# A decoder block with six local-attention layers: four pipeline stages in place of three, feed-forward last, scores and values issued in halves

## What was changed

- A turn issues stage 1 of unit i, stage 2 of i-1, stage 3 of i-2 and the feed-forward part (`hidden`, GELU, `gate`, `ffn_out`, `layer_out`) of i-3. There are 51 turns in place of 50.
- `scores` and `values` are issued in halves of 64 small matmuls, with other work between most halves.
- `xs_hi` and `xs_lo` have two buffers each. `x_lo(i + 1)` is the last work of a turn on DVE, `x_hi(i + 1)` is on ACT after the copy of the turned chunk 0.
- `ln_back` of unit i-2 is the last work of a turn on PE. On POOL `ln_rstd` comes last, and the normalisations of i-1 alternate with the sums of i.
- The first values of unit i-1 end its turn on PE, and their normalisation and turning are in the next turn.
- All three hidden chunks use bank E, each after the gate of the one before. W_o is loaded on its own, earlier.

```diff
-    xh = sb("xs_hi", [P, T], F32R)
-    xl = sb("xs_lo", [P, T], F32R)
+    xh = [sb(f"xs_hi{p}", [P, T], F32R) for p in range(2)]
+    xl = [sb(f"xs_lo{p}", [P, T], F32R) for p in range(2)]
...
-        for i in range(n + 2):
+        for i in range(n + 3):
             l, j = divmod(i, B)
-            on = (i < n, 1 <= i <= n, 2 <= i)
...
+            def load_wo(l):
+
+                sp.wait_ge(wo_done.sem, wo_done.at(l * B, 0))
+                sp.dma_start(wo[:, :, :], wo_d[l].rearrange("(g p) n -> p g n", p=P)).then_inc(odma.sem, 16)
...
+                for j in range(B):
+                    u = l * B + j
+                    if j == 2:
+                        load_wo(l)
+                    spread_v(u, u % 2, 0)
+                    if j == 2:
+                        load_ffn(l)
+                        if l + 1 < L:
+                            load_first_chunks(l + 1)
+                            load_scales(l + 1)
+                    spread_v(u, u % 2, 1)
...
+                for f in range(4):
+                    if s2:
+                        norm(i - 1, 4 + f)
+                    if s1:
                         add(i, f)
+                if s1:
...
+                if s3:
+                    ln_rstd(i - 2)
...
-            def x_hi(u, j, layer0):
-                if not layer0:
-                    act.wait_ge(fin.sem, fin.at(u - B, 2))
-                act.wait_ge(proj.sem, proj.at(u, 0))
-                nc.scalar.activation(xh[:, :], XT[:, j, 0:T], ACT.Copy).then_inc(xs_hi.sem, 1)
+            def x_hi(u):
+                j = u % B
+                act.wait_ge(fin.sem, fin.at(u - B, 2))
+                act.wait_ge(proj.sem, proj.at(u - 1, 0))
...
-            def scores(u, p, t):
-                pe.wait_ge(kept.sem, kept.at(u, 4 * (t + 1)))
-                pe.wait_ge(shifted.sem, shifted.at(u, 2 * t))
-                for a in range(2):
-                    nc.tensor.matmul(A[a][:, :], identb[:, :], maskb[:, t, :].unsqueeze(1).broadcast_to([P, G, DH]),
-                                     start=True, stop=False, skip_group_check=True)
-                for g in range(G):
+            def scores(u, p, t, half):
+                if half == 0:
+                    pe.wait_ge(kept.sem, kept.at(u, 4 * (t + 1)))
+                    pe.wait_ge(shifted.sem, shifted.at(u, 2 * t))
+                    for a in range(2):
+                        nc.tensor.matmul(A[a][:, :], identb[:, :], maskb[:, t, :].unsqueeze(1).broadcast_to([P, G, DH]),
+                                         start=True, stop=False, skip_group_check=True)
...
+                    pe.wait_ge(hact.sem, hact.at(u, k))
+                nc.tensor.matmul(E[0:m, 0:T], w1[:, o:o + m], xnT[:, :], start=True, stop=True)
+                nc.tensor.matmul(E[0:m, T:2 * T], w1[:, FI + o:FI + o + m], xnT[:, :], start=True, stop=True).then_inc(hid.sem, 1)
...
+            def body(i, j, p, on, new, ffn):
+                s1, s2, s3, s4 = on
+                a, b, c, q = i - 1, i - 2, i - 3, 1 - p
                 if s1:
                     project(i, 0, new)
                 if s2:
                     turn_qk(a, 3)
+                if s4:
+                    hidden(c, 0)
+                if s3:
+                    turn_o(b, 0, 0)
+                    turn_o(b, 0, 1)
                 if s1:
                     project(i, 1, new)
+                if s2:
+                    scores(a, q, 0, 0)
+                if s1:
+                    project(i, 2, new)
+                if s2:
+                    scores(a, q, 0, 1)
+                if s4:
+                    hidden(c, 1)
                 if s3:
                     turn_p(b, 1, 0)
                     turn_p(b, 1, 1)
-                if s2:
-                    scores(a, q, 0)
-                if s1:
-                    project(i, 2, new)
-                if s3:
-                    values(b, p, 1)
                 if s1:
                     project(i, 3, new)
                 if s2:
                     turn_qk(a, 4)
                 if s1:
                     project(i, 4, new)
+                if s3:
+                    values(b, p, 1, 0)
+                if s4:
+                    hidden(c, 2)
+                if s1:
+                    project(i, 5, new)
+                if s3:
+                    values(b, p, 1, 1)
+                if s2:
+                    turn_qk(a, 5)
+                if s1:
+                    project(i, 6, new)
+                if s2:
+                    turn_qk(a, 6)
+                if s4:
+                    ffn_out(c)
+                if s1:
+                    project(i, 7, new)
+                if s2:
+                    turn_qk(a, 7)
                 if s3:
                     turn_o(b, 1, 0)
                     turn_o(b, 1, 1)
-                if s2:
-                    turn_qk(a, 5)
-                if s1:
-                    project(i, 5, new)
+                if s1:
+                    project(i, 8, new)
+                if s2:
+                    scores(a, q, 1, 0)
+                    turn_p(a, 0, 0)
+                    turn_p(a, 0, 1)
                 if s3:
                     out_proj(b, p, ffn)
                 if s1:
-                    project(i, 6, new)
-                if s2:
-                    turn_qk(a, 6)
-                    turn_p(a, 0, 0)
+                    project(i, 9, new)
+                if s2:
+                    scores(a, q, 1, 1)
                 if s3:
                     ln_tokens(b)
-                if s2:
-                    turn_p(a, 0, 1)
-                    turn_qk(a, 7)
-                if s1:
-                    project(i, 7, new)
-                if s2:
-                    scores(a, q, 1)
-                if s3:
-                    ln_back(b)
-                if s1:
-                    project(i, 8, new)
-                if s2:
-                    values(a, q, 0)
-                if s3:
-                    hidden(b, 0, None)
-                    hidden(b, 1, a if s2 else b)
-                if s1:
-                    project(i, 9, new)
-                if s2:
-                    turn_o(a, 0, 0)
-                    turn_o(a, 0, 1)
-                if s3:
-                    hidden(b, 2, None)
-                if s1:
-                    turn_qk(i, 0, b if s3 else None)
+                if s1:
+                    turn_qk(i, 0)
                     project(i, 10, new)
+                if s2:
+                    values(a, q, 0, 0)
+                if s1:
                     turn_qk(i, 1)
                     project(i, 11, new)
-                if s3:
-                    ffn_out(b)
+                if s2:
+                    values(a, q, 0, 1)
                 if s1:
                     turn_qk(i, 2)
+                if s3:
+                    ln_back(b, ffn)
...
+            def body(i, j, p, on, new, ffn):
+                s1, s2, s3, s4 = on
+                a, b, c, q = i - 1, i - 2, i - 3, 1 - p
+                if i == 0:
+                    x_lo(0)
+                if s3:
+                    normalise(b, 0, 0)
+                    normalise(b, 0, 1)
+                if s1:
                     rotate(i, 0)
+                if s4:
+                    gate(c, 0)
+                if s1:
                     rotate(i, 1)
                 if new is not None:
-                    for c in range(STAGE, NCH):
-                        split_chunk(new, c)
+                    for k in range(STAGE, NCH):
+                        split_chunk(new, k)
+                if s3:
+                    row_sum(b, 1)
+                if s1:
+                    rotate(i, 2)
                 if s2:
                     row_max(a, 0, 0)
                     row_max(a, 0, 1)
                     take_max(a, 0, 0)
                     take_max(a, 0, 1)
                 if s1:
-                    rotate(i, 2)
+                    rotate(i, 3)
+                if s4:
+                    gate(c, 1)
                 if s3:
                     normalise(b, 1, 0)
                     normalise(b, 1, 1)
-                if s1:
-                    rotate(i, 3)
+                if s4:
+                    gate(c, 2)
+                if s1:
+                    rotate(i, 6)
                 if s2:
                     row_sum(a, 0)
-                if s3:
-                    add_attention(b, jb)
+                if s4:
+                    layer_out(c, c % B)
+                if s1:
+                    rotate(i, 7)
+                    rotate(i, 8)
+                if s3:
+                    add_attention(b, b % B)
+                if s1:
+                    rotate(i, 9)
+                if s3:
                     ln_stats(b)
-                if s1:
-                    rotate(i, 6)
-                if s3:
-                    ln_scale(b)
                 if s2:
                     row_max(a, 1, 0)
...
+                if s3:
+                    ln_scale(b)
```

(176 more changed lines are left out.)

42 lines of the change are left out of this document (5 added, 37 removed).

## What the kernel has to compute

```python
def attn_layer(x, Wqkv, qs, ksc, Wo):      # 16 heads of 64, windows of 32 tokens
    q, k, v = split(x @ Wqkv)              # 128 -> 3 * 1024
    q, k = l2norm(q) * qs, l2norm(k) * ksc
    q = q * cos * scale + rotate_half(q) * sin * scale
    k = k * cos / scale + rotate_half(k) * sin / scale
    attn = softmax(mask(q @ k.T * 8))      # each window sees itself and the one before
    return (attn @ v) @ Wo
def ffn_layer(x, g, bln, W1, b1, W2, b2):
    a, gate = split((layernorm(x) * g + bln) @ W1 + b1)   # 2 * 341
    return a * gelu(gate) @ W2 + b2
for i in range(6):
    x = attn_layer(shift_tokens(x), Wqkv[i], q_scale[i], k_scale[i], Wo[i]) + x
    x = ffn_layer(shift_tokens(x), ln_g[i], ln_b[i], W1[i], b1[i], W2[i], b2[i]) + x
return x
```

## Baseline

| | before |
|---|---|
| median of 3 runs | 2306.39 us |
| profiled execution, its own time | 2308.77 us |
| its span | 2307.0 us |
| granted TensorE clock, mean | 0.933 |
| PE busy | 1876.6 us (81%) |
| DVE busy | 1670.9 us (72%) |
| POOL busy | 1317.4 us (57%) |
| ACT busy | 1236.3 us (54%) |

### Its profile

The page is one execution under the profiler, slowest core; times in us unless marked ns, Lnnn a source line. Parts: engine busy times, 40 slices in busy tenths (PEclk is TensorE's granted clock), DMA queues, the critical chain, the costliest instruction groups (busy, mean ns, idle before and its releaser), DMA issues. The chain is left out here.

```text
span 2307.0 us, 80517 instructions
## 1 busy us (share of the span) xinstructions
PE 1876.6 (81%) x32778; PEld 1421.9 (62%) x32778; DVE 1670.9 (72%) x3371; ACT 1236.3 (54%) x2229; POOL 1317.4 (57%) x2356
## 2 busy tenths in 40 slices
PE   2257787488988889888888979888888888988886
PEld 1124455256776677766666767677666776776764
DVE  4455565568787778777778777877787787778773
ACT  1203554246665556665566655665665566656562
POOL 0000000476776677776677777777676777777760
PEclk9657888689999999999999999999899999999997
DMA  1001000232222232222322223222222222232220
GB/s 28 10 0 28 15 14 0 53 90 58 63 57 55 53 96 59 58 62 51 92 58 53 55 60 92 56 55 57 59 71 76 56 57 56 57 77 56 60 55 19
DMA packets 121209, 122.69 MB, mean 53 GB/s; under 512 B 54342, under 2 KB 70932, under 8 KB 120852
## 3 DMA queue, kind: packets, MB, share of 16 engines
q1 hardware_dynamic: 120852, 117.67, 20.5%
HBM read 22.14 MB, written 1.05 MB: 10 GB/s over the span
## 5 line engine op out<-in xcount | busy, mean ns | idle before, releaser
L373 POOL TENSOR_TENSOR rotated<-times_cos,times_sin 128x512 f32<-128x512 f32 x384 | 491.1, 1284 | 298.3 <-DVE times_sin L797 297.2
L454 ACT ACTIVATE squares<-bank 128x512 f32<-128x512 f32 x384 | 229.5, 598 | 415.6 <-PE bank L589 404.5
L381 POOL TENSOR_TENSOR rotated<-rotated,inv_norm 128x512 f32<-128x512 f32 x384 | 388.4, 1043 | 3.9
L587 PE MATMUL bank<-w_hi,xs_hi 128*128 128x512 f32 x576 | 298.1, 518 | 99.5 <-DVE xs_lo L783 78.8
L794 DVE TENSOR_TENSOR times_cos<-bank,rotary_tables 128x512 f32<-128x512 f32 x384 | 261.5, 681 | 114.8 <-ACT squares L454 90.8
L797 DVE TENSOR_TENSOR times_sin<-bank,rotary_tables 128x512 f32<-128x512 f32 x384 | 261.4, 681 | 0.0
L799 DVE TENSOR_REDUCE sum_squares<-squares 128x8 f32<-128x512 f32 x384 | 259.5, 676 | 0.0
L640 PE MATMUL bank<-v_windows,probT 64*32 64x64 f32 x12288 | 168.4, 225 | 101.2 <-issue 100.3
L598 PE MATMUL bank<-ident,rotated 128*128 128x128 f32 x1536 | 240.6, 281 | 4.8 <-ACT kT L472 0.8
L339 POOL MEMSET three_halves<- 128x32 f32 x1 | 0.1, 126 | 420.9 <-POOLq L1241 420.9
L589 PE MATMUL bank<-w_hi,xs_lo 128*128 128x512 f32 x576 | 235.1, 408 | 0.0
(11 more groups left out here) (235 smaller groups left out, 3809.4 us busy)
## 6 DMA issues: line engine op xcount, KB each, us to landing
v_windows<-v_tokens SPq DMA_DIRECT2D x1440, 64.0 KB
w_stage<-in_Wqkv_dram SPq DMA_DIRECT2D x36, 256.0 KB, 3.6
w_o<-in_Wo_dram SPq DMA_DIRECT2D x6, 512.0 KB
ctx_tok<-in_ctx_dram SPq DMA_DIRECT2D x8, 256.0 KB, 2.8
w<-in_W_dram SPq DMA_DIRECT2D x6, 341.0 KB
x_tok<-in_x_dram SPq DMA_DIRECT2D x8, 128.0 KB, 2.8
mask_rows<-in_mask_dram SPq DMA_DIRECT2D x8, 128.0 KB, 3.0
out_dram<-y_tok SPq DMA_DIRECT2D x8, 128.0 KB, 1.8
```

The source lines that it names most:

```text
L373: nc.gpsimd.tensor_tensor(U[:, f // 4, f % 4, :], tc[:, f % 2, :], ts[:, f % 2, :], ALU.add).then_inc(added.sem, 1)
L381: nc.gpsimd.tensor_tensor(v, v, r, ALU.mult).then_inc(scaled.sem, 1)
L587: nc.tensor.matmul(out, xh[:, tok], wh[:, c, :], start=True, stop=False)
```

## Expected

PE was taken to set the pace, its 4.7 us idle a turn bounding the gain; 1.3 + 1.1 + 0.6 - 1.0 = 2.0 us a turn, 96 us over 48 turns, less 8 us, gave 2218 us (range 2155 to 2285).

## On the chip

Change in run time: +4.8%.

The changed kernel takes 2416.24 us (median of 4 runs, 2413.36 to 2418.05) against 2305.86 us for the kernel before: a ratio of 1.0484, 95% interval 1.0465 to 1.0502. It is slower by some 110 us, where 88 us less were forecast.

What follows compares the result with a forecast made beforehand.

Steps and rivals of the forecast that it cites:

- Bank E makes the hidden chunks serial, but spread over the turn, so it costs nothing: Feed-forward part: sharing bank E makes the three hidden chunks serial, but spread over the turn; no term in the sum.
- Two buffers for x give 1.3 us a turn: Before the first projection: a second x buffer takes most of PE's 1.5 us a turn wait for xs_lo, gaining 1.3 us.
- Halves of the bursts give 1.1 us a turn: Bursts of values on PE: halves with projections between remove about half of the 2.2 us a turn gap, gaining 1.1 us.
- DVE's looser waits give 0.6 us a turn: DVE waits 3.0 us a turn for the output projection; longer distance between stages loosens this, gaining 0.6 us.
- The end of the turn costs 1 us: ln_back on PE ahead of the next projection, its input ending a DVE and POOL chain, gives back about 1 us a turn.
- the way to the slower side: Chain to ln_back costs PE 3 us or more a turn while burst gaps stay: about 2345 us; slower chance 0.09 overall.
- The extra turn costs 8 us: One more turn, with only a feed-forward part in it, adds about 8 us to the whole time.
- PE's work stays the same: In the layers the work of each engine stays the same; PE was busy 32.9 us of a 37.6 us turn.

## Looking back

### Why the prediction was wrong

The main cause of the 110 us: on DVE the gate of the second hidden chunk stands behind the row maxima and one more rotary product. All three hidden chunks now share one PSUM bank, so the third chunk on PE waits for that gate (3.3 us a turn), its GELU on ACT comes late (ACT stood 5.53 us for it in the turn shown), and behind that GELU, in ACT's fixed order, stand a 1.28 us table load, a 1.06 us exp, two copies and the square that DVE's next rotary product waits for. That closes a loop over DVE, PE and ACT, and each of the three stands still in it for a time. With that one gate moved ahead of the row maxima, and nothing else, the kernel took 2297.26 us in place of 2416.24 us, 119 us less and 0.45% under the kernel before, and ACT's wait for that GELU was 1.22 us in the turn looked at.

Point by point:

- *Bank E makes the hidden chunks serial, but spread over the turn, so it costs nothing.* This is the step that failed: it got no term in the sum, and the loop that it closed cost the 119 us that moving the gate gave back. The spread on PE was there; the gate on which the third chunk depends was late on another engine. The time of the GELU before it was not the reason: in the trace the second GELU ran at 1499.09 and its gate only at 1505.55, for DVE had other work ahead of it. One bank is not the loss by itself, since with the gate early the bank is still one. By the kernel's code it is a condition of the wait; a second bank was not run.
- *Two buffers for x give 1.3 us a turn.* They give nothing by themselves: with them alone in the kernel before it took 2308.08 us (ratio 1.0005, 0.9985 to 1.0026). PE's wait of 39.3 us in 1000 us for xs_lo went. But in an ordinary turn it had been 1.11 us, and at most 0.2 us of it came back; and the first turn of each layer became 3.0 us longer, for there DVE waits for the last chunks of the new weights (ACT stood 6.36 us for their DMA), and PE waits for the rotary products behind them. The prediction's 1.5 us a turn was a mean over two kinds of turns.
- *Halves of the bursts give 1.1 us a turn.* The gap inside the bursts went, from 58.5 us in 1000 us to none, more than forecast. With the second values whole again it came back in 7 of 25 turns (11.5 us in 1000 us). The reading of it, instructions that don't arrive fast enough, fits the trace: in the kernel before all 52 gaps from 1000 to 2000 us ended 1.2 to 1.6 us after a 16 KB packet had landed on the queue that brings instructions (q8), though these come only every 7 us or so (136 in that time). What the gap is worth by itself was not run. But the whole new order with the loop loosened (the gate early) is only 0.5 us a turn faster than the old one (37.06 against 37.58 us), although 3.7 us of such waits on PE went with it. The two waits were counted as if PE alone set the pace; with the gate early PE stands 63.0 us in 1000 us for rotary products of DVE instead.
- *DVE's looser waits give 0.6 us a turn.* The wait for the output projection fell from 3.0 to 2.0 us a turn, but that for the squares rose from 1.7 to 3.0, and 4.2 us of wait for the values came in.
- *The end of the turn costs 1 us.* The wait at ln_back is 0.65 us a turn (16.4 us in 25.3 turns). This was right in kind and not the loss; the way to the slower side that the prediction named, this chain, did not happen, and a slower time came by another one.
- *The extra turn costs 8 us.* It costs about 12 us: from the last projection to the end of the span it is 83.6 us in place of 71.7. With the gate early it is 81.6 us (2204.5 to 2286.1), 9.9 us more than before. The estimate was low by 2 to 4 us.
- *PE's work stays the same.* The instructions do; their speed doesn't. Behind the pause of some 3.4 us PE ran at half clock, for about 3 us in one turn looked at and over the whole of 6.0 us in another, and the mean clock in the layers fell from 0.98 to 0.92. With the two levels 1.00 and 0.50, 0.92 is 16% of the time at half clock, by estimate 6 us a turn. Busy time of PE went from 32.8 to 34.2 us a turn (871.81 us in 26.6 turns, 863.55 in 25.3). This is a consequence of the pause, and it lengthens the chain too: the third chunk's matmuls took 1.9 us behind it (1506.08 to 1508.00) and 1.1 us in the kernel with the gate early (1510.46 to 1511.55).
- *The way to the slower side, about 2345 us, by 3 us or more at the end of each turn.* That wait was 0.65 us, and the sum is off too: 3 us a turn with the burst gaps left, less the forecast 1.3 and 0.6 us, is 1.1 us a turn or 53 us, and with 8 us for the extra turn some 2367 us.

A first explanation after the result also fell. It took PE and DVE alone: DVE waits 4.2 us a turn for the second half of the values, which stood behind the waiting hidden chunk. With the values put ahead of it the kernel took 2409.78 us, since DVE then waited for the square instead; with the hidden chunk put behind the values, so that PE no longer stood at it, the kernel took 2513.42 us. Both had left ACT out. With the exp moved behind the square on ACT (and the values whole) it took 2350.86 us, which shows ACT's order as a link of the loop. How the loss divides between the slow clock and the order of work is not shown. That the gate's late place is the cause rests on the kernel with that gate moved; which of the waits behind it carries how much is read from the traces.

The Trainium skill, "ScalarE: Activation LUTs", section "What ACT_TABLE_LOAD costs", gives about 1283 ns for a load and another 1380 ns of drain for each switch of table set. The trace agrees on the load (1.28 us) and shows no drain: the load began 0.02 us after the GELU ended and the exp 0.02 us after the load. The measurement decides here.

### What to carry to other kernels

When a stage is moved in a pipeline of engines that each keep their own order, follow every serial chain through all of its engines and look at what stands ahead of each link in that engine's list, and what stands behind it: a small operation queued behind 4 us of other work, ahead of a table load and a square that the first engine needs, closes a loop. Waits of one engine don't add up to a gain, even where it is the busiest; take one away alone and see what takes its place. After a reordering, a wait in the list is a place to look and not yet a cause: here DVE stood 4.2 us a turn for the values, and taking that wait away changed the time by 0.3%. And a wait divided evenly over the turns may belong to a few of them: look at an ordinary turn and at the first of a layer before you price it.

### What the runs showed of the hardware

A pause of PE can be paid for twice. After the 3.41 us pause the granted clock was 0.57 and then 0.50 of 2.4 GHz over the next pieces. A shorter pause was followed by it too, but not each time. In the kernel with the gate of the second hidden chunk ahead of the row maxima (2297.26 us), PE stood idle for 1.81 us ahead of a projection at 1513.36 and was at 0.50 soon after:

```profile
1511.60:1513.30 1.70, 0.00 (x0) 0.00 (x0) 1.70 (x4) 1.68 (x2) 0.00 (x0) 1.00 0.00 0
1513.30:1514.30 1.00, 0.94 (x3) 0.49 (x3) 0.60 (x2) 0.99 (x2) 0.92 (x1) 0.79 0.00 0
1514.30:1517.00 2.70, 2.70 (x71) 2.20 (x71) 1.27 (x3) 0.93 (x3) 1.92 (x8) 0.50 0.01 3
```

The drop then falls on work that was issued without a break (2.70 us busy of 2.70). The same projection waited as long in other turns of that kernel, and the clock stayed at 1.00:

```profile
1105.55 0.50 PE L594 MATMUL bank<-w_hi,xs_hi 128*128 128x512 f32 x1 [1.80 <-DVE times_sin L815]
...
1040.00:1140.00 100.00, 92.30 (x1869) 70.55 (x1867) 81.45 (x153) 60.73 (x104) 74.92 (x127) 1.00 0.32 81
```

The Trainium skill, "TensorE: Matmul & The Clock Gate", section "What's actually happening", has 1.2 and 2.4 GHz as the only two levels; the traces agree, with 0.50 and 1.00 in pieces that lie within one level.
